# Rounding the high parts of two tiles in one ScalarE instruction in a two-layer feature-interaction kernel

## Chip, cores and metric

The kernel runs on one core of a Trainium2 chip. The metric is the device time of one execution in microseconds. Three runs of the kernel before took 1812.01, 1814.22 and 1810.71 us, so their median is 1812.01 us.

## What is computed

The input x has 1024 rows (B) of 64 fields (F) of 32 numbers (E). Two layers form all products of two fields and mix them with weights:

```python
def _cin_layer(x0, hidden, W, b, n_fields, h_prev):
    Wr = W.reshape(W.shape[0], n_fields, h_prev)
    z = jnp.einsum('ofh,bef,beh->boe', Wr, x0, hidden) + b[:, None]
    return jax.nn.relu(z)
z1 = _cin_layer(x0, x0, W1, b1, F, F)           # 128 outputs
direct1, nxt = (z1[:, :H1, :], z1[:, H1:, :])
z2 = _cin_layer(x0, jnp.transpose(nxt, (0, 2, 1)), W2, b2, F, H1)   # 64 outputs
y = jnp.sum(jnp.concatenate([direct1, z2], axis=1), axis=-1)
```

All B*E = 32768 columns are independent until the last sum over E.

## The kernel before

The columns are cut into 32 chunks of 1024 (NCH, CH). A chunk of layer 1 is four steps q (L1G = 4), so there are 128 of them (NQ). Each step multiplies four shifted copies of the inputs (the fine tiles, `x_fine`) by one coarse tile (`x_coarse`) and so makes four product tiles of 128x1024 (NA = 4). Layer 1 is done in a split precision: ScalarE rounds each product tile to its high part (`round_high`, line 440, tile `high1` with four slots), GpSimd subtracts to get the low part (`rest`, line 231, `low1`), and TensorE multiplies high by two weight parts and low by one (line 345, six matmuls a tile). Layer 2 has eight groups g a chunk (L2G = 8) with full-precision products and eight matmuls each of 64 columns (line 358). It trails layer 1: step q also carries the groups 2q-10 and 2q-9 (`first_g`, LAG = 10). The steps run to q = 132.

Every engine has its own instruction list in a fixed order, and semaphores tie the lists together. With q = 4m for the first step of chunk m:

- SyncE issues the loads: the coarse tiles of layer 1 (`load_coarse`, line 174, two steps ahead), the 2 MB of fine tiles of a chunk (`load_fine`, line 166, at steps 4m+1 from q = 9 to q = 121, which is 29 times) and the shifted copies of the hidden layer (`rotate_hidden`, lines 190 to 192). At step 4m+1 the order is: wait for GpSimd's product of group 8m-9, two hidden copies, the fine load, then the coarse tile of step 4m+3.
- ScalarE copies each coarse tile into PSUM (`copy1` line 419 for layer 1, `copy2` line 433 for layer 2), reads the hidden part of a finished chunk (`read_hidden`, line 451) and its direct part (`read_direct`, line 458), squares (line 408), and rounds. Its order in one step is `copy2`, [`read_hidden` at 4m], `round_high(q, 0)`, `copy2`, `round_high(q, 1)`, [`read_direct` at 4m], `copy1(q + 1)`, `round_high(q, 2)`, `round_high(q, 3)`, then [`square` at 4m+2] or [`read_z2` at 4m+1].
- VectorE makes the four product tiles of layer 1 in one instruction (line 287) and three or four of each group of layer 2 (line 296).
- GpSimd runs four `rest` a step, each waiting for its own count of `hi_made`, and then `help2`, which makes the fourth product of the odd groups (line 242).
- TensorE runs the 24 matmuls of the step's layer 1, tile by tile as the low parts come, and then the 32 of its two groups.

A tile of `high1` is free again when TensorE has counted it in `tiles1_used`.

Of the kernel before, what the change touches and what calls it, by code (L numbers as in the profile page):

```python
# [22 lines left out]
NQ = NCH * L1G  # L23
# [5 lines left out]
PAIRS1 = 2  # L29
HIGHS = 4  # L30
# [6 lines left out]
def first_g(q):  # L37
    return 2 * q - LAG
# [6 lines left out]
def seq1(q):  # L45
    return q + min(max(first_g(q), 0), NG)
# [19 lines left out]
def cin_program(nc, xT, w1f, w1r, w1d, w2t, b1, b2, y):  # L66
# [3 lines left out]
    ACT = mybir.ActivationFunctionType  # L70
# [3 lines left out]
    with ctx:  # L74
        def sb(name, shape, dtype=fp32):
            return ctx.enter_context(nc.sbuf_tensor(name, shape, dtype))

        def sem(name):
            return ctx.enter_context(nc.semaphore(name))
# [8 lines left out]
        pairs1 = sb("pairs1", [P, PAIRS1, NA, CH])  # L88
        high1 = sb("high1", [P, HIGHS, CH], fp32r)
# [38 lines left out]
        hi_made = sem("hi_made")  # L128
        lo_made = sem("lo_made")
        tiles1_used = sem("tiles1_used")  # L130
# [259 lines left out]
        def _(act):  # L390
# [5 lines left out]
            def round_w1(q):  # L396
                act.wait_ge(w1_summed, q + 1 + q // (L1G - 1))
                k = q * NA
                nc.scalar.activation(w1_hi[:, k:k + NA], w1_sum[:, k:k + NA], ACT.Copy).then_inc(w1_hi_made, 1)

            def square(c):
                if c == 0:
                    act.wait_ge(first_fine[0], 32)
                else:
                    act.wait_ge(fine_ready[c % FINE], fine_count(c))
                    act.wait_ge(squares_used, c)
                for h in range(2):
                    nc.scalar.activation(squares[F * h:F * h + F, :],  # L408
                                         x_fine[F * h:F * h + F, c % FINE, 0, h * HALF:(h + 1) * HALF],
                                         ACT.Square).then_inc(squares_made, 1)  # L410

            def copy1(q):
                if q >= NQ:
                    return
                s = seq1(q)
                act.wait_ge(xc_ready[q % XC], 32 * (q // XC + 1))
                if s >= 2:
                    act.wait_ge(pairs_made, s - 1)
                nc.scalar.activation(coarse_ps[:, s % 2], x_coarse[:, q % XC], ACT.Copy).then_inc(copied, 1)  # L419

            def copy2(g):
                if not 0 <= g < NG:
                    return
                s = seq2(g)
                if g % L2G == 0:
                    act.wait_ge(hidden_made, 2 * (g // L2G + 1))
                    source = h_base[:]
                else:
                    j = hc_index(g)
                    act.wait_ge(hc_ready[j % HC], 32 * (j // HC + 1))  # L430
                    source = h_coarse[:, j % HC]
                act.wait_ge(pairs_made, s - 1)
                nc.scalar.activation(coarse_ps[:, s % 2], source, ACT.Copy).then_inc(copied, 1)  # L433

            def round_high(q, a):
                t = q * NA + a
                act.wait_ge(pairs_made, seq1(q) + 1)
                if t >= HIGHS:
                    act.wait_ge(tiles1_used, t - HIGHS + 1)
                nc.scalar.activation(high1[:, t % HIGHS], pairs1[:, q % PAIRS1, a], ACT.Copy).then_inc(hi_made, 1)  # L440

            def read_hidden(c):
                act.wait_ge(tiles1_used, (c + 1) * L1G * NA)
                if c > 0:

                    j = hc_index(c * L2G - 1)
                    act.wait_ge(hc_ready[j % HC], 32 * (j // HC + 1))
                    if is_helped((c - 1) * L2G):
                        act.wait_ge(helped_made, helped((c - 1) * L2G))
                for h in range(2):  # L450
                    nc.scalar.activation(h_base[F * h:F * h + F, :], z1[H1:O1].rearrange("p h n -> p (h n)"),  # L451
                                         ACT.Relu, bias=b1_sb[H1:O1, :]).then_inc(hidden_made, 1)

            def read_direct(c):
                if c > 0:
                    act.wait_ge(reduced1, c)
                for h in range(2):
                    rd = nc.scalar.activation(relus[F * h:F * h + F, 0, :], z1[0:H1, h, :], ACT.Relu,  # L458
                                              bias=b1_sb[0:H1, :])
                rd.then_inc(z1_read, 1)  # L460

            def read_z2(c):
                act.wait_ge(pairs2_used, (c + 1) * L2G)
                if c > 0:
                    act.wait_ge(reduced2, c)
                nc.scalar.activation(relus[:, 1, :], z2[:, :], ACT.Relu, bias=b2_sb[:]).then_inc(z2_read, 1)  # L466

            def copy_out(g):
                act.wait_ge(turned, g + 1)
                if g > 0:  # L470
                    act.wait_ge(y_stored, 32 * g)
                nc.scalar.activation(y_sb[:].rearrange("p (h k o) -> p h k o", h=2, k=2),
                                     z_out[:, :, :].rearrange("p k (h o) -> p h k o", h=2),
                                     ACT.Copy).then_inc(y_copied, 1)
# [14 lines left out]
            for q in range(LAST_Q + 1):  # L489
                copy2(first_g(q))  # L490
                if q < L1G:
                    round_w1(q)
                if q % L1G == 0 and 0 < q <= NQ:
                    read_hidden(q // L1G - 1)
                if q < NQ:
                    round_high(q, 0)
                copy2(first_g(q) + 1)
                if q < NQ:
                    round_high(q, 1)
                if q % L1G == 0 and 0 < q <= NQ:  # L500
                    read_direct(q // L1G - 1)
                copy1(q + 1)
                if q < NQ:
                    round_high(q, 2)
                    round_high(q, 3)
                if q % L1G == 2 and q // L1G + 1 < NCH:
                    square(q // L1G + 1)
                if q % L1G == 1 and q >= 9:
                    read_z2((q - 9) // L1G)
                if q % (L1G * GRP) == 12 and q > 12:  # L510
                    copy_out((q - 12) // (L1G * GRP) - 1)
# [37 lines left out]
```

## Time and profile before

| | |
|---|---|
| median of three runs | 1812.01 us |
| the profiled execution, own time | 1814.63 us |
| its span, first to last instruction | 1812.8 us |
| mean granted clock of TensorE | 0.992 of full speed |
| busy: TensorE, VectorE, GpSimd, ScalarE | 94%, 87%, 84%, 58% of the span |

The profile is of one execution. A busy share is a mean over the whole span and does not say which engine is waited for; the chain of waits, followed back from the last instruction, does. PE is TensorE, PEld its weight loads, DVE VectorE, ACT ScalarE, POOL GpSimd, SP SyncE with its DMA queue SPq. A line such as L440 is the line of the kernel. Times in a view are microseconds from the start of the span.

### The profile page before, as it was taken

What the parts mean: (1) busy time and instruction counts of PE and PEld (TensorE: products, weight loads), DVE (VectorE), ACT (ScalarE), POOL (GpSimd) and SP (SyncE); (2) the same over time, 40 slices, a digit from 0 to 9 for tenths busy, and PEclk for the clock granted to TensorE, in tenths of its full rate; (3) what the DMA queues carried; (4) which work ended last, traced back from release to release, by engine and by line L of the source; (5) the groups of instructions that cost most, each with busy time, mean ns of one, the idle gap of its engine ahead of it and who ended that gap; (6) DMA issues with size and microseconds to landing.
All of it is one profiled execution on the core that took longest, in us unless ns stands there. A gap on an engine that the chain in (4) does not pass through costs nothing.

```text
span 1812.8 us, 19492 instructions
## 1 busy us (share of the span) xinstructions
PE 1698.7 (94%) x7304; PEld 854.8 (47%) x7304; DVE 1585.7 (87%) x460; ACT 1058.0 (58%) x1129; POOL 1524.8 (84%) x651
## 2 busy tenths in 40 slices
PE   2599999999999999999999999999999999999997
PEld 1345445445445445445454445445445445445442
DVE  3599988999898899898898899998998999898985
ACT  2565656665656665656665656665656665656641
POOL 3789889889889889889889889889889889889883
PEclk9799999999999999999999999999999999999999
DMA  9346665576765576765576665576665576665532
GB/s 228 90 106 158 154 146 130 131 162 149 162 145 129 132 165 143 163 145 129 131 162 142 160 145 132 128 162 147 158 146 129 130 163 149 160 145 130 132 94 52
DMA packets 76767, 256.69 MB, mean 142 GB/s; under 512 B 12928, under 2 KB 14080, under 8 KB 76544
## 3 DMA queue, kind: packets, MB, share of 16 engines
q1 hardware_dynamic: 74912, 252.23, 60.2%
q10 hardware_dynamic: 1760, 3.21, 0.8%
q8 instruction: 57, 0.93, 0.2%
q14 instruction: 38, 0.31, 0.1%
HBM read 137.43 MB, written 0.52 MB: 76 GB/s over the span
## 4 chain that ended last, share of the span: by engine, by line
PE 29%; DMA 23%; POOL 16%; ACT 14%; issue 10%; SPq 5%; DVE 2%; ACTq 1%; DVEq 0%; POOLq 0%
DMA x_coarse<-xT 23%; PE z L358 15%; PE z L345 14%; POOL low L231 12%; ACT high L440 6%; POOL pairs L242 4%; SPq L166 3%; ACT relus L458 2%; ACT h_base L451 2%; SPq L192 2%; ACT coarse_ps L433 2%; ACT coarse_ps L419 2%; SPq L174 1%; DVE pairs L296 1%; DVE pairs L287 1%
## 5 line engine op out<-in xcount | busy, mean ns | idle before, releaser
L231 POOL TENSOR_TENSOR low<-pairs,high 128x1024 fp32r<-128x1024 f32 x512 | 1212.5, 2398 | 254.3 <-ACT high L440 251.9
L296 DVE TENSOR_TENSOR pairs<-x_fine,coarse_ps 128x3072 f32<-128x3072 f32 (+1 forms) x256 | 988.6, 3863 | 166.6 <-PE z L358 115.1
L358 PE MATMUL z<-pairs,w 128*64 128x512 f32 x4096 | 908.4, 596 | 6.5 <-DVE pairs L296 5.7
L440 ACT ACTIVATE high<-pairs 128x1024 fp32r<-128x1024 f32 x512 | 523.7, 1047 | 191.5 <-DVE pairs L287 184.2
L287 DVE TENSOR_TENSOR pairs<-x_fine,coarse_ps 128x4096 f32<-128x4096 f32 x127 | 560.6, 4414 | 23.7 <-ACT coarse_ps L419 23.7
L358 PEld LDWEIGHTS z<-pairs,w 128*64 128x64 f32 x4096 | 283.3, 137 | 567.0 <-issue 555.6
L345 PE MATMUL z<-high,w_hi 128*128 128x512 f32 x1024 | 428.0, 418 | 83.6 <-POOL low L231 83.5
L345 PE MATMUL z<-high,w_lo 128*128 128x512 f32 x1024 | 402.2, 393 | 0.0
L345 PE MATMUL z<-low,w_hi 128*128 128x512 f32 x1024 | 401.0, 392 | 0.0
L242 POOL TENSOR_TENSOR pairs<-x_fine,h_coarse 128x1024 f32<-128x1024 f32 x132 | 318.2, 2411 | 18.8 <-ACT coarse_ps L433 16.2
L345 PEld LDWEIGHTS z<-high,w_hi 128*128 128x128 f32 x1024 | 192.9, 188 | 263.8 <-POOL low L231 117.9
L433 ACT ACTIVATE coarse_ps<-h_coarse 128x1024 f32<-128x1024 f32 x224 | 227.7, 1017 | 98.2 <-DVE pairs L296 61.6
L419 ACT ACTIVATE coarse_ps<-x_coarse 128x1024 f32<-128x1024 f32 x128 | 130.9, 1023 | 210.8 <-DMA x_coarse<-xT 119.7
L345 PEld LDWEIGHTS z<-low,w_hi 128*128 128x128 f32 x1024 | 193.2, 189 | 43.2
L345 PEld LDWEIGHTS z<-high,w_lo 128*128 128x128 f32 x1024 | 193.7, 189 | 31.7
L451 ACT ACTIVATE h_base<-z,b_sb 64x1024 f32<-64x1024 f32 x64 | 71.0, 1110 | 152.4 <-PE z L345 151.6
L466 ACT ACTIVATE relus<-z,b_sb 128x512 f32<-128x512 f32 x32 | 22.1, 689 | 82.7 <-PE z L358 82.7
L331 PE MATMUL z<-squares,diag 64*128 64x512 f32 x128 | 38.0, 672 | 18.7 <-ACT squares L408 12.9
L458 ACT ACTIVATE relus<-z,b_sb 64x512 f32<-64x512 f32 x64 | 43.7, 683 | 1.2
L408 ACT ACTIVATE squares<-x_fine 64x512 f32<-64x512 f32 x64 | 39.9, 623 | 0.8
L433 ACT ACTIVATE coarse_ps<-h_base 128x1024 f32<-128x1024 f32 x32 | 32.3, 1010 | 0.0
L301 DVE TENSOR_REDUCE sums<-relus 128x16 f32<-128x512 f32 x32 | 21.7, 680 | 10.6 <-ACT relus L458 10.6
(18 smaller groups left out, 61.9 us busy)
## 6 DMA issues: line engine op xcount, KB each, us to landing
h_coarse<-h_base SPq DMA_DIRECT2D x448, 256.0 KB, 4.4
x_coarse<-xT SPq DMA_DIRECT2D x256, 256.0 KB, 5.4
x_fine<-xT SPq DMA_DIRECT2D x62, 1024.0 KB, 12.2
x_fine<-xT SPq DMA_DIRECT2D x8, 256.0 KB, 10.3
pairs<-w1f ACTq DMA_DIRECT2D x4, 256.0 KB, 15.7
pairs<-w1r ACTq DMA_DIRECT2D x4, 256.0 KB, 18.4
w<-w2t ACTq DMA_DIRECT2D x1, 1024.0 KB, 31.5
y<-y_sb SPq DMA_DIRECT2D x8, 64.0 KB
```

Source lines behind the costliest of these rows:

```text
L166: sp.dma_start(x_fine[F * u:F * u + F, c % FINE], source).then_inc(fine_ready[c % FINE], 16)
L231: nc.gpsimd.tensor_tensor(low1[:, q % PAIRS1, a], pairs1[:, q % PAIRS1, a], high1[:, t % HIGHS].bitcast(fp32), ALU.subtract).then_inc(lo_m ...
L242: nc.gpsimd.tensor_tensor(pairs2[:, g % PAIRS2, NA - 1], x_fine[:, (g // L2G) % FINE, NA - 1], coarse, ALU.mult).then_inc(helped_made, 1)
L287: nc.vector.tensor_tensor(pairs1[:, q % PAIRS1], x_fine[:, c % FINE], spread(s), ALU.mult).then_inc(pairs_made, 1)
L296: nc.vector.tensor_tensor(pairs2[:, g % PAIRS2, 0:n], x_fine[:, c % FINE, 0:n], spread(s, n), ALU.mult).then_inc(pairs_made, 1)
L345: mm = nc.tensor.matmul(z1[:, h, :], w[:, k * NA + a, :], p[:, h * HALF:(h + 1) * HALF], start=False, stop=(k == L1G - 1 and a == NA - 1 a ...
L358: mm = nc.tensor.matmul(z2[F * h:F * h + F, :], w2[:, NA * b + a, :], pairs2[:, g % PAIRS2, a, h * HALF:(h + 1) * HALF], start=(b == 0 and ...
L419: nc.scalar.activation(coarse_ps[:, s % 2], x_coarse[:, q % XC], ACT.Copy).then_inc(copied, 1)
L433: nc.scalar.activation(coarse_ps[:, s % 2], source, ACT.Copy).then_inc(copied, 1)
L440: nc.scalar.activation(high1[:, t % HIGHS], pairs1[:, q % PAIRS1, a], ACT.Copy).then_inc(hi_made, 1)
L451: nc.scalar.activation(h_base[F * h:F * h + F, :], z1[H1:O1].rearrange("p h n -> p (h n)"), ACT.Relu, bias=b1_sb[H1:O1, :]).then_inc(hidde ...
L458: rd = nc.scalar.activation(relus[F * h:F * h + F, 0, :], z1[0:H1, h, :], ACT.Relu, bias=b1_sb[0:H1, :])
```

## The change

Two tiles are rounded by one instruction of 128x2048 in place of two of 128x1024: tiles 0 and 1 where tile 0 stood, tiles 2 and 3 where tile 2 stood. The instruction waits for both slots of `high1` to be free, and `hi_made` rises by two when both tiles are done.

```diff
             def round_high(q, a):
+
                 t = q * NA + a
                 act.wait_ge(pairs_made, seq1(q) + 1)
                 if t >= HIGHS:
-                    act.wait_ge(tiles1_used, t - HIGHS + 1)
-                nc.scalar.activation(high1[:, t % HIGHS], pairs1[:, q % PAIRS1, a], ACT.Copy).then_inc(hi_made, 1)
+                    act.wait_ge(tiles1_used, t + 1 - HIGHS + 1)
+                nc.scalar.activation(high1[:, t % HIGHS:t % HIGHS + 2], pairs1[:, q % PAIRS1, a:a + 2],
+                                     ACT.Copy).then_inc(hi_made, 2)
...
                 if q < NQ:
                     round_high(q, 0)
                 copy2(first_g(q) + 1)
-                if q < NQ:
-                    round_high(q, 1)
                 if q % L1G == 0 and 0 < q <= NQ:
                     read_direct(q // L1G - 1)
                 copy1(q + 1)
                 if q < NQ:
                     round_high(q, 2)
-                    round_high(q, 3)
```

## Rows read from the trace of the kernel before

**Rows 1.** The profile page, part 4: the chain that ended last, by engine.
```profile
PE 29%; DMA 23%; POOL 16%; ACT 14%; issue 10%; SPq 5%; DVE 2%; ACTq 1%; DVEq 0%; POOLq 0%
```

**Rows 2.** Busy time by engine, one chunk (start:end, length, PE, PEld, DVE, ACT, POOL, clock, DMA share, GB/s).
```profile
890.04:944.12 54.08, 52.67 (x231) 26.61 (x228) 49.25 (x15) 32.91 (x35) 47.22 (x20) 1.00 0.63 146
```

**Rows 3.** The chain in order of time, one chunk (start, duration, what).
```profile
888.92 1.11 ACT h_base L451
...
895.35 1.07 ACT high L440
...
901.25 2.38 POOL pairs L242
...
903.70 0.48 SPq L192
...
907.34 13.22 DMA x_coarse<-xT
...
921.54 1.05 ACT high L440
...
927.50 1.66 PE z L345 x6
```

**Rows 4.** Timeline of GpSimd (start, duration, line, operation, [idle before <-releaser]).
```profile
891.19 4.72 POOL L231 TENSOR_TENSOR low<-pairs,high 128x1024 fp32r<-128x1024 f32 x2 [3.69 <-ACT high L440]
896.48 4.77 POOL L231 TENSOR_TENSOR low<-pairs,high 128x1024 fp32r<-128x1024 f32 x2 [0.57 <-ACT high L440]
...
903.56 9.44 POOL L231 TENSOR_TENSOR low<-pairs,high 128x1024 fp32r<-128x1024 f32 x4
...
915.52 4.72 POOL L231 TENSOR_TENSOR low<-pairs,high 128x1024 fp32r<-128x1024 f32 x2 [0.15 <-ACT high L440]
922.66 2.42 POOL L231 TENSOR_TENSOR low<-pairs,high 128x1024 fp32r<-128x1024 f32 x1 [2.42 <-ACT high L440]
```

**Rows 5.** Timeline of ScalarE, the same chunk.
```profile
890.06 1.06 ACT L440 ACTIVATE high<-pairs 128x1024 fp32r<-128x1024 f32 x1
891.02 1.01 ACT L433 ACTIVATE coarse_ps<-h_coarse 128x1024 f32<-128x1024 f32 x1
...
893.03 1.38 ACT L458 ACTIVATE relus<-z,b_sb 64x512 f32<-64x512 f32 x2
894.31 1.01 ACT L419 ACTIVATE coarse_ps<-x_coarse 128x1024 f32<-128x1024 f32 x1
...
900.38 1.06 ACT L440 ACTIVATE high<-pairs 128x1024 fp32r<-128x1024 f32 x1 [2.11 <-DVE pairs L287]
...
914.38 1.06 ACT L440 ACTIVATE high<-pairs 128x1024 fp32r<-128x1024 f32 x1 [2.75 <-DVE pairs L287]
...
920.58 1.03 ACT L419 ACTIVATE coarse_ps<-x_coarse 128x1024 f32<-128x1024 f32 x1 [3.25 <-DMA x_coarse<-xT]
```

**Rows 6.** ScalarE's instructions by line and shape, whole span (busy us, mean ns).
```profile
L440 ACT ACTIVATE high<-pairs 128x1024 fp32r<-128x1024 f32 x512 | 523.7, 1047 | 191.5 <-DVE pairs L287 184.2 <-DVE pairs L284 5.2 <-PE z L345 0.6
...
L399 ACT ACTIVATE w_hi<-pairs 128x512 fp32r<-128x512 f32 x4 | 2.5, 622 | 3.5 <-DMA b_sb<-b 2.6 <-DVE pairs L262 0.9
```

**Rows 7.** Waits, whole span (total us, times, longest).
```profile
ACT coarse_ps L419 <- DMA x_coarse<-xT: 119.7, 30, 19.9
```

**Rows 8.** Timeline of VectorE, the same chunk.
```profile
892.06 3.35 DVE L296 TENSOR_TENSOR pairs<-x_fine,coarse_ps 128x3072 f32<-128x3072 f32 x1 [1.27 <-ACT coarse_ps L433]
...
906.66 3.35 DVE L296 TENSOR_TENSOR pairs<-x_fine,coarse_ps 128x3072 f32<-128x3072 f32 x1 [1.99 <-PE z L358]
```

**Rows 9.** Timeline of GpSimd near the start and the end of the span.
```profile
68.45 9.41 POOL L231 TENSOR_TENSOR low<-pairs,high 128x1024 fp32r<-128x1024 f32 x4 [0.90 <-ACT high L440]
83.03 18.90 POOL L231 TENSOR_TENSOR low<-pairs,high 128x1024 fp32r<-128x1024 f32 x8 [5.17 <-ACT high L440]
...
1737.32 4.76 POOL L231 TENSOR_TENSOR low<-pairs,high 128x1024 fp32r<-128x1024 f32 x2 [1.21 <-ACT high L440]
```

**Rows 10.** Timeline of TensorE: the last matmul of tile 1 of step 4m+1.
```profile
912.54 0.39 PE L345 MATMUL z<-low,w_hi 128*128 128x512 f32 x1
```

## The prediction

> **What bounds the kernel now.** I read the busy shares first: TensorE, VectorE and GpSimd are all above 80%, so they do not name the bound. The chain of waits does [rows 1]: no engine holds more than 29% of it, and 23% is a DMA, the load of the coarse tile. The end is set by a loop that goes through all of them. The busy table of one chunk confirms it: in 54.08 us TensorE works 52.67, VectorE 49.25, GpSimd 47.22, ScalarE 32.91 [rows 2]. Nobody is full.
>
> The chain in order of time shows the loop [rows 3], and the same pieces return every 54.08 us. For the first step of a chunk, q = 4m: TensorE ends the chunk before, ScalarE reads the hidden layer until 890.03, rounds tile 0, copies, rounds tile 1, reads the direct part, copies the next coarse tile (894.41), rounds tile 2 (895.35 to 896.42). GpSimd takes the low parts of tiles 2 and 3, makes the product of group 8m-9 and ends at 903.63. That product releases SyncE at 903.70, which puts the hidden copies, 2 MB of fine tiles and then one coarse tile on its queue. The coarse tile is issued at 907.34 and lands 13.22 us later at 920.56. ScalarE has waited 3.25 us for it [rows 5]; it copies it and rounds tile 2 of step 4m+2 (921.54 to 922.59), GpSimd has waited 2.42 us for that [rows 4] and makes low parts 2 and 3, TensorE takes tile 3 at 927.50, runs its two groups and the next 24 matmuls, and the hidden layer is read again: the loop is closed. The fine load is issued in 29 steps, and ScalarE waited 30 times for a coarse tile, 119.7 us, of which 19.9 is one wait near the start [rows 7]; the other 29 are (119.7 - 19.9) / 29 = 3.4 us each, the size seen above. So I count 29 turns of the loop.
>
> The roundings stand in it at three places: tile 0 and tile 2 of step 4m, and tile 2 of step 4m+2. In each of these the consumer waits for the first of two tiles, never for the second: GpSimd needs 4.72 us for two low parts [rows 4], and the second rounding takes about 1 us.
>
> **The price of the new instruction.** No row has 2048 elements. The nearest below is the rounding of 1024, 1.047 us; if a second thousand were free the pair would cost that. The nearest above is two of them, 2.09 us. Between them I go by slope: 128x512 with the same types takes 0.622 [rows 6], so 512 more cost 1.047 - 0.622 = 0.425, and 1024 more 0.85. The pair is then 1.047 + 0.85 = 1.90 us. I take this value, since both rows are the same operation with the same kinds of operands. It saves 2.09 - 1.90 = 0.20 of ScalarE's busy time a pair, and it gives the first tile free 0.85 us later.
>
> **Part one, step 4m.** Before, tile 0's rounding ran from 890.06 for 1.06, the copy began 0.96 after it at 891.02, tile 1 lay between copy and direct read, the direct read began at 893.03 [rows 5], the coarse copy at 894.31, tile 2's rounding at 895.35. After: the pair ends at 890.06 + 1.06 + 0.85 = 891.97; the copy begins 0.10 before that, as now, at 891.87; the direct read follows the copy's 1.01 at 892.88; the two further gaps of now, 1.28 (893.03 to 894.31) and 1.04 (894.31 to 895.35), put the second pair at 895.20; it ends at 895.20 + 1.07 + 0.85 = 897.12, against 896.42 now. That is 0.70 later. GpSimd: low part 0 begins 0.85 later, at 892.04, two of them end at 896.76, so its idle 0.57 [rows 4] swallows most of this and the second pair is what comes last. All after it moves with it: low parts, the product at 901.25, the issue of the fine load, and the landing of the coarse tile, as nothing of this core's earlier transfers on the chain lies between. Cost: +0.70 a turn.
>
> **Part two, step 4m+2.** The coarse copy waits for the landing, so it is late by 0.70, and the pair after it ends another 0.85 later than tile 2's rounding did (921.54 to 922.59 now [rows 3]). GpSimd already waits there for 2.42 us, TensorE waits for GpSimd's low part. The first pair of this step is late too (0.70 through VectorE, 0.85 of its own: low part 0 at 917.1 in place of 915.52), but its two low parts end by 921.8 (917.1 + 4.72) and the second pair at 924.1 (922.59 + 0.70 + 0.85), so it is covered. Cost: +0.85 a turn.
>
> **What is late without a cost.** In step 4m+1 the pair ends at 900.38 + 1.91 = 902.3; GpSimd is at its previous work until 903.56 now [rows 4, 5]. VectorE's product of group 8m-9 waits for the copy that now stands behind the pair; its wait of 1.27 grows by 0.85 [rows 8], which makes that pair end at 903.15, still before GpSimd's 904.26 (903.56 + 0.70). Further on VectorE waits 1.99 us for TensorE [rows 8] and the 0.85 goes into that. Without this cover, each would cost up to 0.85 a turn. In step 4m+3 GpSimd arrives after the first pair too (it takes four low parts in a row as in step 4m+1).
>
> **The wider wait.** A first pair now needs tile 1 of the step before used, a second pair tile 3, where the first of its roundings needed one tile less. Behind the waiting pair stand ScalarE's copies, and VectorE waits for these. The closest place I found: tile 1 of step 4m+1 is used at 912.93 [rows 10], the pair begins at 914.38 at the earliest, held by VectorE [rows 5]; 1.45 us to spare. Cost nothing; if TensorE came more than 1.45 us later against VectorE, the excess would count.
>
> **Edges and sum.** Ahead of the first turn GpSimd waits for a first rounding at two places, 0.90 at 68.45 and 5.17 at 83.03 (each +0.85); the last chunk has no fine load, but GpSimd waits for a second rounding all the same, 1.21 at 1737.32 [rows 9], so I give it a full turn. Edges: 0.85 + 0.85 + 1.55 = 3.25. Sum: 29 x (0.70 + 0.85) + 3.25 = 48.2 us. The profiled execution took 1814.63, so 1862.8; it lies 2.6 above the median of the three runs, and against the median the sum gives 1860.2. I predict 1860.
>
> **Rivals.**
> *Half of it:* the landing of the coarse tile does not follow its issue, because other traffic sets it; ScalarE's wait of 3.25 shrinks by 0.70 and only part two counts: 29 x 0.85 + 3.25 = 27.9, so 1840. For it: the DMA engines are busy 0.63 of the chunk [rows 2]. Against: in the chain the DMA piece begins with SyncE's issue, which follows GpSimd's product [rows 3]. 11%.
> *A new wait:* the wider wait on the used tiles, or the late copy for VectorE, decides in some step. One microsecond of it a turn adds 29 us: 1889. Against: 1.45 us to spare. 9%.
> *A short pair (the other side):* if ScalarE takes the second thousand of elements faster than the slope says, the ends come nearer. With a pair of d, part one is the later of d - 1.63 (by GpSimd) and 2d - 3.13 (by ScalarE), and part two is d - 1.06. The two sum to nothing at d = 1.35; below that the kernel is faster, down to -0.57 a turn at d = 1.06 (GpSimd's idle time before low part 2 is gone): 29 x 0.57 = 16.5, so 1795.5. For it: nothing of this length is in the trace. Against: the slope of [rows 6]. 4%, half of it within 0.2%.
> *The saved instructions reach the end:* an instruction has a fixed part of 0.622 - 0.425 = 0.197 us [rows 6]; 256 pairs save it once each, 50 us of ScalarE, and if ScalarE set the pace this would give 1762. Against: it is busy 32.91 of 54.08 us [rows 2]. 2%. The Trainium skill speaks for this one: the page "VectorE: DVE Perf Modes", section on the TRN2 errata, says that ScalarE pays a fixed latency between instructions, which one large tile pays once and many small ones each time. The trace agrees that there is a fixed part; by that rule alone the change would be a gain.
> *The instruction does not come as one* but as two, with one signal: then d is 2.0 as two back-to-back ones take now, part one 0.87, part two 0.94, in all 1868; this lies in the range of the forecast.
>
> **How the numbers follow.** The forecast has 74%, with its own range 1854 (d = 1.85) to 1877 (d = 2.09: 1.05 + 1.03 a turn, 60 + 4 us). The range 1838 to 1877 adds the half case and leaves 15% out. A measurement of this kernel tells about 0.2% (3.6 us) from no change. Faster: 2% + 2% = 4%; same: 2%; slower: 94%.
>
> **What would show it.** In the profile after: 256 instructions of 128x2048 at line 440 near 1.90 us; the chunk's period 55.6 in place of 54.08; the chain with the same DMA piece of about 13.2 us; ScalarE's wait for the coarse tile unchanged near 3.3; GpSimd's waits in a chunk grown from 6.8 (3.69 + 0.57 + 0.15 + 2.42) to about 8.4; TensorE's busy time unchanged. If the ScalarE wait for the coarse tile is near 2.6 instead, the half case holds. If ScalarE's roundings wait for TensorE, it is the wider wait. A granted clock under 1.00 in mid-run would be something I did not count.

## Result and the profile after

The changed kernel takes 1862.93 us (median of four runs, 1860.90 to 1864.29) beside 1813.05 for the kernel before (four runs). The ratio is 1.0276, with a 95% interval of 1.0258 to 1.0294: 49.9 us or 2.8% slower. The forecast was 1860, the range 1838 to 1877.

The new instruction, by line and shape over the whole span (busy us, mean ns, idle before and its releasers), where [rows 6] had the old one:

```profile
L441 ACT ACTIVATE high<-pairs 128x2048 fp32r<-128x2048 f32 x256 | 488.5, 1908 | 235.8 <-DVE pairs L287 218.1 <-PE z L345 8.5 <-DVE pairs L284 5.5
```

It takes 1.908 us; the slope gave 1.90. ScalarE is busy 523.7 - 488.5 = 35.2 us less on the roundings, and the kernel is 50 us longer. (The prediction counted on 50 us of ScalarE, 0.20 a pair. It left out that instructions in a row already overlapped by 0.1 us: the copy started at 891.02 while a rounding of 1.06 ran from 890.06 [rows 5].)

One chunk, busy time by engine (columns as in [rows 2]):

```profile
915.57:971.36 55.79, 52.97 (x232) 26.53 (x228) 49.21 (x15) 32.04 (x28) 47.17 (x20) 1.00 0.61 142
```

TensorE, VectorE and GpSimd are as busy as before within 0.3 us and ScalarE 0.9 less, in a longer chunk; the granted clock is still 1.00. The reads of the hidden layer mark the chunks. The timeline of ScalarE shows the reads at the start of the first and at the end of the last of 29 turns, for the kernel before and then after:

```profile
129.01 2.25 ACT L451 ACTIVATE h_base<-z,b_sb 64x1024 f32<-64x1024 f32 x2 [4.54 <-PE z L345]
...
1703.67 2.25 ACT L451 ACTIVATE h_base<-z,b_sb 64x1024 f32<-64x1024 f32 x2 [4.55 <-PE z L345]
```

```profile
132.95 2.25 ACT L453 ACTIVATE h_base<-z,b_sb 64x1024 f32<-64x1024 f32 x2 [4.54 <-PE z L345]
...
1751.53 2.24 ACT L453 ACTIVATE h_base<-z,b_sb 64x1024 f32<-64x1024 f32 x2 [4.58 <-PE z L345]
```

A turn took (1703.67 - 129.01) / 29 = 54.30 us and takes (1751.53 - 132.95) / 29 = 55.81, so 1.51 more; 29 of these are 43.9 us. Another 3.9 us are lost ahead of the first of them (132.95 - 129.01), and the end gives back 0.5: the spans of the two profiled executions differ by 1860.1 - 1812.8 = 47.3, the medians by 49.9.

Where the 1.51 lies is read from the timeline of ScalarE and that of GpSimd in one chunk after the change, against [rows 4, 5]:

```profile
915.61 1.91 ACT L441 ACTIVATE high<-pairs 128x2048 fp32r<-128x2048 f32 x1
917.42 1.01 ACT L433 ACTIVATE coarse_ps<-h_coarse 128x1024 f32<-128x1024 f32 x1
918.46 1.38 ACT L460 ACTIVATE relus<-z,b_sb 64x512 f32<-64x512 f32 x2
919.74 1.01 ACT L419 ACTIVATE coarse_ps<-x_coarse 128x1024 f32<-128x1024 f32 x1
920.77 1.92 ACT L441 ACTIVATE high<-pairs 128x2048 fp32r<-128x2048 f32 x1
...
947.01 1.03 ACT L419 ACTIVATE coarse_ps<-x_coarse 128x1024 f32<-128x1024 f32 x1 [3.50 <-DMA x_coarse<-xT]
```

```profile
917.59 4.73 POOL L231 TENSOR_TENSOR low<-pairs,high 128x1024 fp32r<-128x1024 f32 x2 [4.60 <-ACT high L441]
922.76 4.75 POOL L231 TENSOR_TENSOR low<-pairs,high 128x1024 fp32r<-128x1024 f32 x2 [0.44 <-ACT high L441]
...
942.68 4.71 POOL L231 TENSOR_TENSOR low<-pairs,high 128x1024 fp32r<-128x1024 f32 x2 [1.06 <-ACT high L441]
949.95 4.75 POOL L231 TENSOR_TENSOR low<-pairs,high 128x1024 fp32r<-128x1024 f32 x2 [2.56 <-ACT high L441]
```

At step 4m, from the start of the first rounding to low part 2: 922.76 - 915.61 = 7.15 us, before 896.48 - 890.06 = 6.42: 0.73 more (forecast 0.70). At step 4m+2, from the start of the coarse copy to low part 2: 949.95 - 947.01 = 2.94, before 922.66 - 920.58 = 2.08: 0.86 more (forecast 0.85). GpSimd's four waits are 4.60 + 0.44 + 1.06 + 2.56 = 8.66 (forecast 8.4, before 6.8).

One view changed in a way that misleads. The page's chain by engine, and the same chain in order of time around step 4m+2:

```profile
PE 35%; POOL 32%; issue 13%; ACT 9%; DVE 8%; DMA 2%; ACTq 1%; SPq 0%; POOLq 0%; DVEq 0%
```

```profile
942.68 4.71 POOL low L231 x2
947.39 2.52 issue
949.92 0.02 POOLq L240
949.93 0.02 issue
949.95 4.76 POOL low L231 x2
```

The share of the DMA fell from 23% [rows 1] to 2%, as if the landing had left the loop. But the chain calls 2.52 us "issue" where GpSimd's timeline has a wait of 2.56 for ScalarE's rounding, and ScalarE's has a wait of 3.50 for the landing ahead of it. The view lost the thread at a wait and went back along GpSimd. That the landing still counts is tested below.

### The profile page after: what moved, and what is told of

The parts are those of the page before. It is cut to its first block, busy times and chain, and to the rows that moved or that the text cites. A ratio compares the mean times of both kernels' runs of the same rounds, so it can differ in the third digit from the quotient of the medians.

```text
span 1860.1 us, 18984 instructions
## 1 busy us (share of the span) xinstructions
PE 1708.0 (92%) x7304; PEld 855.3 (46%) x7304; DVE 1587.3 (85%) x460; ACT 1030.2 (55%) x873; POOL 1523.3 (82%) x651
## 4 chain that ended last, share of the span: by engine, by line
PE 35%; POOL 32%; issue 13%; ACT 9%; DVE 8%; DMA 2%; ACTq 1%; SPq 0%; POOLq 0%; DVEq 0%
POOL low L231 32%; PE z L358 19%; PE z L345 16%; DVE pairs L287 8%; ACT high L441 6%; DMA x_coarse<-xT 2%; ACT h_base L453 2%; DMA h_coarse<-h_base 0%; DVE pairs L296 0%; DVE w_lo L268 0%; DVE pairs L262 0%; POOL pairs L242 0%; ACTq L394 0%; ACTq L393 0%; PE z L331 0%
## 5 line engine op out<-in xcount | busy, mean ns | idle before, releaser
L441 ACT ACTIVATE high<-pairs 128x2048 fp32r<-128x2048 f32 x256 | 488.5, 1908 | 235.8 <-DVE pairs L287 218.1
```

Of the source, the lines that this page charges most:

```text
L441: nc.scalar.activation(high1[:, t % HIGHS:t % HIGHS + 2], pairs1[:, q % PAIRS1, a:a + 2], ACT.Copy).then_inc(hi_made, 2)
```

## Experiments

All ratios are to runs of the kernel before beside them on the same chip; 1% is 18.1 us. Its median was 1812.09 us beside the runs of the halves, of the odd steps and of the order without the fusion, 1811.70 beside those of steps 4m, of steps 4m+2 and of the landing, and 1811.99 beside those of the better order.

**Each half of the change alone.** In `round_high`, n is 2 for a pair and 1 otherwise; the second tile of a pair gets no instruction of its own. The first run has the condition shown, the second run `a == 2`:

```diff
+            def paired(q, a):
+                return a == 0
...
+                n = 2 if paired(q, a) else 1
                 if t >= HIGHS:
-                    act.wait_ge(tiles1_used, t - HIGHS + 1)
+                    act.wait_ge(tiles1_used, t + n - 1 - HIGHS + 1)
...
-                if q < NQ:
+                if q < NQ and not paired(q, 0):
                     round_high(q, 1)
```

> Tiles 0 and 1 share an instruction, tiles 2 and 3 keep one each. My theory (the loop through the coarse tile's landing, priced by the first tile's delay): at step 4m the second rounding ends a little earlier, GpSimd's low part 2 is late by 0.29 us (896.77 in place of 896.48) as its idle 0.57 covers the rest; at step 4m+2 nothing. 29 x 0.29 + about 2 at the edges = 10 us more than before: 1823. Rival (every late first tile costs the same, so each half of the change bears half): 25 us more, 1838.

Measured: 1.0048 (1.0035 to 1.0060), 1820.90 us beside 1812.09: 8.8 us more.

> Tiles 2 and 3 share an instruction, tiles 0 and 1 keep one each. My theory: tile 2's high part is late by 0.85 us at step 4m, where nothing is saved ahead of it, and by 0.85 at step 4m+2: 29 x 1.70 + 1.7 = 51 us more than before, 1864, as much as the whole change. Rival (each half bears half): 25 us more, 1838.

Measured: 1.0291 (1.0277 to 1.0305), 1864.54 us: 52.5 us more. The second pairs alone cost as much as the whole change (the two intervals overlap), so the halves do not simply add. GpSimd's timeline with first pairs alone, at step 4m, shows why they cost little:

```profile
896.06 9.45 POOL L231 TENSOR_TENSOR low<-pairs,high 128x1024 fp32r<-128x1024 f32 x4 [4.59 <-ACT high L444]
```

It starts later (an idle time of 4.59 in place of 3.69), but the idle 0.57 between low parts 1 and 2 [rows 4] is gone: four run without a gap. With second pairs alone the same gap grows to 1.44 at step 4m, and GpSimd's wait at step 4m+2 from 2.42 to 3.29:

```profile
922.26 4.75 POOL L231 TENSOR_TENSOR low<-pairs,high 128x1024 fp32r<-128x1024 f32 x2 [1.44 <-ACT high L444]
...
949.29 4.76 POOL L231 TENSOR_TENSOR low<-pairs,high 128x1024 fp32r<-128x1024 f32 x2 [3.29 <-ACT high L444]
```

**Each step of the chunk alone.** The same edit with other conditions: both pairs at steps 4m (`a % 2 == 0 and q % L1G == 0`), at steps 4m+2, or at steps 4m+1 and 4m+3.

> Both pairs at steps 4m alone, one tile each elsewhere. My theory: part one of the sum by itself, 29 x 0.70 + 1.5 at the edges = 22 us more than before, 1835. Rival (the coarse tile's landing does not follow its issue, so ScalarE's wait for it shrinks and absorbs this): within 4 us of before, and that wait shrinks from 3.3 to 2.6 us.

Measured: 1.0119 (1.0104 to 1.0135), 1833.60 us beside 1811.70: 21.9 us more. ScalarE's waits for a coarse tile:

```profile
ACT coarse_ps L419 <- DMA x_coarse<-xT: 115.5, 30, 18.2
```

Less the one at the start (18.2) that is (115.5 - 18.2) / 29 = 3.36 us each, 3.44 before: the landing moved with its issue and absorbed next to nothing of the 0.70. The half case falls.

> Both pairs at steps 4m+2 alone. My theory: part two by itself, 29 x 0.85 + 0.85 at the end = 25.5 us more than before, 1838. Rival (GpSimd's wait there is not on the loop): within 4 us of before.

Measured: 1.0132 (1.0118 to 1.0146), 1835.94 us: 24.2 us more.

> Both pairs, but only in steps 4m+1 and 4m+3 (64 of 128 steps); the other steps round one tile each. My theory: GpSimd is still at earlier work when these pairs end, so no change, within 4 us of before. Rival (every step pays): half of the change's 50 us, 1838.

Measured: 1.0020 (1.0012 to 1.0029), 1815.74 us beside 1812.09: 3.7 us more. That is far from the rival's 25, but not nothing, and the interval leaves no change out. No loss shows in the loop. In this run's profile the first and the last turn's reads of the hidden layer are

```profile
131.75 2.25 ACT L456 ACTIVATE h_base<-z,b_sb 64x1024 f32<-64x1024 f32 x2 [4.54 <-PE z L345]
...
1705.48 2.25 ACT L456 ACTIVATE h_base<-z,b_sb 64x1024 f32<-64x1024 f32 x2 [4.54 <-PE z L345]
```

which is 54.27 us a turn, as before (54.30), with 2.7 us lost ahead of it. But the end of this execution is 2.6 us shorter than before's (106.52 us behind the last of these reads, in place of 109.13), and its span of 1812.0 us is no longer than 1812.8. So the profile shows a late start and an unchanged loop; how the 3.7 us between the medians divide over start and end is not shown. The three parts together, 21.9 + 24.2 + 3.7 = 49.8, are close to the 49.9 of the whole change.

**The order without the fusion.** Tile 1 is rounded right behind tile 0, as in the change, but by its own instruction:

```diff
                     round_high(q, 0)
+                    round_high(q, 1)
                 copy2(first_g(q) + 1)
-                if q < NQ:
-                    round_high(q, 1)
```

> Tile 1's rounding stands right behind tile 0's, as in the change, but each tile keeps its own instruction and signal; so does the wait for its own slot. My theory: the first tile is as early as before and the order costs nothing, within 4 us of before. Rival (the copy and with it VectorE's product that now stand behind two roundings are what costs): most of the 50 us, about 1855.

Measured: 0.9999 (0.9990 to 1.0008), 1811.97 us. The copy that stands behind two roundings costs nothing that shows. (The wait for two free slots is not in this run either. It is no rival in the loop: with the whole change ScalarE's roundings waited for TensorE three times, all at the start.) With the run of first pairs this says that what counts is the signal of the first tile, and only where GpSimd waits for it.

**The landing.** SyncE puts the coarse tile ahead of the fine tiles on its queue:

```diff
+                load_coarse(q + XC)
                 if q % L1G == 1 and q >= 9:
                     load_fine((q - 9) // L1G + FINE)
-                load_coarse(q + XC)
```

> The kernel before, but SyncE puts the coarse tile of step 4m+3 on its queue ahead of the 2 MB of fine tiles instead of behind them. My theory: the landing closes the loop, so ScalarE's wait of 3.3 us for it goes away, GpSimd's wait of 2.4 at step 4m+2 too, and a chunk shrinks from 54.1 to between 51.7 and 52.7 us, where TensorE is nearly full: 40 to 70 us less than before, about 1760. Rival (the landing is only the last piece that the view happens to name, as with the changed kernel, whose chain shows 2% of DMA): within 10 us of before.

Measured: 0.9844 (0.9830 to 0.9857), 1783.43 us: 28.3 us less. The sign is as expected and the rival falls, but the gain is well short of 40 to 70.

> The changed kernel with the same reordering of SyncE's queue. My theory: with the landing off the loop the pairs cost less than half of their 50 us, so this is 1765 to 1785. Rival (the pairs cost 50 us whatever the landing does): 50 us above the reordered kernel with one tile each.

Measured: 1.0056 (1.0043 to 1.0069), 1821.75 us: 38.3 us above the reordered kernel. This expectation missed; the pairs cost three quarters as much without the landing as with it. Against the changed kernel (1.0276) the reordering is worth 2.1%, so the landing did bind that kernel too, whatever its chain shows.

The chain in order of time of the reordered kernel with one tile each says what came next:

```profile
934.39 0.91 ACT coarse_ps L419
935.30 0.02 issue
935.33 1.07 ACT high L440
936.40 0.07 issue
936.46 0.93 POOL low L231
937.40 1.44 issue
938.84 2.40 POOL low L231
941.24 0.04 issue
941.28 1.66 PE z L345 x6
942.95 7.02 PE z L358 x32
949.96 5.67 PE z L345 x24
```

From there TensorE runs without a gap until the hidden layer is read at 981.03. The reads are at 927.77 and 981.03, 53.26 us apart. The landing is gone, but the stretch of step 4m (hidden layer, rounding, copy, rounding, direct read, coarse copy, rounding, two low parts) still stands between two runs of TensorE, and part one of the loss is on it. My theory took the landing for the only way round; there is a second one through the hidden layer, 1.0 us shorter (54.30 to 53.26).

Part one is not all of the 38.3 us. In the reordered kernel with pairs a turn takes 54.46 us, 1.19 more ((1710.68 - 131.33) / 29 against (1673.66 - 128.87) / 29 = 53.27). Step 4m gives 0.73 of this: from the start of its first rounding to low part 2 it is 957.50 - 950.35 = 7.15 in place of 936.46 - 930.04 = 6.42. GpSimd's timeline at step 4m+2 shows what else is late:

```profile
922.96 4.71 POOL L231 TENSOR_TENSOR low<-pairs,high 128x1024 fp32r<-128x1024 f32 x2 [1.07 <-ACT high L444]
928.84 4.77 POOL L231 TENSOR_TENSOR low<-pairs,high 128x1024 fp32r<-128x1024 f32 x2 [1.17 <-ACT high L444]
```

Without pairs these two waits are 0.17 and 1.21. No DMA is behind them: ScalarE's coarse copy there waits 2.11 us for VectorE. The chain of this run passes through VectorE's product of step 4m+2, the first pair, these low parts and TensorE, where without pairs it stays with TensorE. So the pairs open a third way round, and part two finds a wait on it; that it makes up the other 0.46 a turn follows from this chain and was not tested by itself.

**A better order.** ScalarE rounds tiles 2 and 3 ahead of the coarse copy of the next step:

```diff
-                copy1(q + 1)
                 if q < NQ:
                     round_high(q, 2)
                     round_high(q, 3)
+                copy1(q + 1)
```

> The kernel before, but ScalarE rounds tiles 2 and 3 ahead of the coarse copy of the next step instead of behind it. My theory (what counts is when the first tile that GpSimd lacks is rounded): at step 4m low part 2 comes 0.57 us earlier, at step 4m+2 it no longer waits for the landing, up to 2.4 us earlier, until TensorE's own work or the landing through VectorE's product ends a chunk at about 52.7 in place of 54.08 us: 29 x 1.4 = 40 us less, 1772. Rival (the landing gates the chunk anyway, through VectorE's product of the next step): only the 0.57 counts, 16 us less, 1796.

Measured: 0.9741 (0.9727 to 0.9754), 1765.19 us: 46.8 us less, more than expected. GpSimd's four low parts now run without a gap in steps 4m+2 (first line) and 4m (second line), as its timeline shows:

```profile
893.19 9.45 POOL L231 TENSOR_TENSOR low<-pairs,high 128x1024 fp32r<-128x1024 f32 x4
...
922.09 9.44 POOL L231 TENSOR_TENSOR low<-pairs,high 128x1024 fp32r<-128x1024 f32 x4 [4.46 <-ACT high L440]
```

> The same, with the coarse tile also ahead of the fine tiles in SyncE's queue. My theory: both waits are gone and the 0.57 at step 4m too, so a chunk is 53.26 - 0.57 = 52.7 us, 1768. Rival (TensorE's work sets the 53.26 us of the kernel with the reordered queue alone): as that one, 1783.

Measured: 0.9742 (0.9729 to 0.9756), 1765.31 us. The reordered queue adds nothing once no rounding waits behind the landing.

> The same again, with the pairs of the change. My theory: the second pairs now have cover, but the first pair at step 4m makes GpSimd 0.85 us later, all of which counts as the idle 0.57 behind it is gone, and the first pair of step 4m+2 may add as much: 25 to 46 us above the kernel with one tile each, 1793 to 1814. Rival (only the second pairs ever cost, as the run with first pairs alone showed only 9 us): within 9 us of it.

Measured: 0.9895 (0.9882 to 0.9909), 1793.01 us: 27.7 us above the same kernel with one tile each. Now the first pair of step 4m costs what its late signal is worth; it is the only rounding in a turn of this run's chain. A turn of this kernel:

```profile
880.02 2.25 ACT L453 ACTIVATE h_base<-z,b_sb 64x1024 f32<-64x1024 f32 x2 [4.54 <-PE z L345]
...
933.51 2.25 ACT L453 ACTIVATE h_base<-z,b_sb 64x1024 f32<-64x1024 f32 x2 [4.54 <-PE z L345]
```

It takes 53.49 us. On average a turn takes 53.50 ((1682.65 - 131.13) / 29), and in the same kernel with one tile each 52.66 ((1656.58 - 129.41) / 29). So a turn costs 0.84 more, the time of one pair's second thousand elements (1.908 - 1.047 = 0.86). The same pair was forecast at 0.29 a turn where the idle 0.57 stood behind it, and the run of first pairs alone took 8.8 us more in all.

## Why the prediction held, and where it missed

- **The price.** 1.90 us by slope, 1.908 measured. The short pair falls; 256 instructions of 128x2048 are there, so the instruction does come as one.
- **Part one and part two.** 0.70 and 0.85 a turn were forecast; the traces show 0.73 and 0.86, the runs of the two steps alone 21.9 and 24.2 us where 22 and 25.5 were expected. The turn grew by 1.51 in place of 1.55. In the profiles of the two single runs it grew by 0.62 and 0.73, 1.35 together; between two executions of kernels that take the same time it differed by 0.1 (54.30 before, 54.20 in the run that only moves a rounding), so these differences are not read further.
- **The cover of steps 4m+1 and 4m+3.** It held in the loop (54.27 us a turn with pairs in these steps alone).
- **The wider wait, and the start: here the prediction failed.** I wrote that the wider wait costs nothing, from a place in mid-run with 1.45 us to spare, and gave the start 1.70 us for two late first tiles. The start lost 3.94. ScalarE's roundings now wait 8.5 us for TensorE over the span, 0.6 before [rows 6]. There are three waits, and the first, at 30.37, lies ahead of the landing of a coarse tile that ScalarE copies at 50.83. The other two:

```profile
60.83 1.92 ACT L441 ACTIVATE high<-pairs 128x2048 fp32r<-128x2048 f32 x1 [1.61 <-PE z L345]
...
94.41 1.92 ACT L441 ACTIVATE high<-pairs 128x2048 fp32r<-128x2048 f32 x1 [3.44 <-PE z L345]
```

  GpSimd's timeline says what they cost, before (the line ahead of those in [rows 9]) and after:

```profile
52.64 14.91 POOL L231 TENSOR_TENSOR low<-pairs,high 128x1024 fp32r<-128x1024 f32 x6 [15.34 <-ACT high L440]
```

```profile
53.76 14.90 POOL L231 TENSOR_TENSOR low<-pairs,high 128x1024 fp32r<-128x1024 f32 x6 [15.37 <-ACT high L441]
70.48 9.39 POOL L231 TENSOR_TENSOR low<-pairs,high 128x1024 fp32r<-128x1024 f32 x4 [1.81 <-ACT high L441]
85.88 9.39 POOL L231 TENSOR_TENSOR low<-pairs,high 128x1024 fp32r<-128x1024 f32 x4 [6.01 <-ACT high L441]
96.41 9.44 POOL L231 TENSOR_TENSOR low<-pairs,high 128x1024 fp32r<-128x1024 f32 x4 [1.14 <-ACT high L441]
```

  The sum left out a wait: at 52.64 too GpSimd waited for the first of two tiles. It now starts 1.12 later, 0.27 by a later landing in this execution and 0.85 by the pair. VectorE's instruction L268 ends 5.25 us behind that start before and 5.26 after, so the delay goes on (why it follows GpSimd is not shown). The two late tiles of the forecast come on top, 70.48 for 68.45 and 85.88 for 83.03, which is 2.85 in all. Then eight low parts ran without a stop before; now GpSimd stops after four and waits 1.14 for the pair that waited 3.44 for TensorE. That is the wider wait's price, and the sum is 3.99 of the 3.94. The wait at 60.83 held up nothing, as GpSimd had six low parts in a row to make. The run with pairs in odd steps shows the same two additions: low parts at 53.61 in place of 52.64, and a wait of 0.88 at 95.12.
- **The end** was given 1.55 us and gave back 0.5. The last turn, from 1703.67 to 1756.96 before and from 1751.53 to 1805.97 after, did grow, by 1.15. The stretch behind it is 1.7 shorter, and that is TensorE's clock. The last 32 matmuls of layer 2 in the chain, before and after:

```profile
1798.34 8.78 PE z L358 x32
```

```profile
1847.29 7.09 PE z L358 x32
```

  Before, they ran at a mean granted clock of 0.81 (so in part at 1.2 and not at 2.4 GHz), behind an idle time of 3.63 us; after, at 1.00. After the change the 8.78 us at 0.81 are there too, but one group earlier (1836.64), behind 2.07 us of idle time and ahead of a wait of 1.87 us for VectorE. The run that only moves a rounding ends with 8.78 us as well, so this is no effect of the pairs. The errors at the edges nearly cancel (3.94 - 0.5 beside 3.25), and that is luck.
- **The rivals.** Half of it: fallen, as the landing followed its issue. A new wait: true for the start alone, where it cost 1.14 us. Saved instructions: ScalarE did gain 35 us and the kernel none. By the Trainium skill's page "VectorE: DVE Perf Modes", section on the TRN2 errata, one large tile pays the fixed latency once; the saving in busy time agrees, and no run here shows it in the kernel's time.
- **One claim beside the sum** was too simple: that the loop is the landing's. Two loops share step 4m, and taking the landing away left the second; with pairs a third through VectorE's product holds step 4m+2 as well, so the pairs cost 38.3 us there and not less than 25.

## What to carry to other kernels

Two tiles in one instruction signal both at the end of the second, so ask for each pair whether its consumer was waiting for the first. If so it pays the second half (0.85 us here), less the idle time that the consumer has before its next tile (0.57 at step 4m); if not, the loop here paid nothing. The saved instructions gave nothing back. What stands ahead of a rounding on its engine matters in the same way: moving the roundings ahead of a copy that waits for a DMA gained 2.6%, where fusing them lost 2.8%. A chain of waits names one loop; when it is broken, look for the next within a microsecond before you count the gain.

## What was not expected of the hardware

Nothing in ScalarE's durations. The new shape, 128x2048, took 1.908 us, in line with 0.622 for 512 and 1.047 for 1024 elements, and the instruction behind it started 0.1 us before its end (917.42 after a start at 915.61) as behind the shorter one.
